# Decay attention stage: one projection each for queries and keys, with the rotated partner made by a partition swap instead of a second projection

**Trace summary.** The page is one execution under the profiler, slowest core; times in us unless marked ns, Lnnn a source line. Parts: engine busy times, 40 slices in busy tenths (PEclk is TensorE's granted clock), DMA queues, the critical chain, the costliest instruction groups (busy, mean ns, idle before and its releaser), DMA issues. The chain is left out here.

```text
span 5149.8 us, 78105 instructions
## 1 busy us (share of the span) xinstructions
PE 4454.1 (86%) x25808; PEld 2629.7 (51%) x25808; DVE 3447.9 (67%) x6949; ACT 2330.4 (45%) x3902; POOL 1481.1 (29%) x1300
## 2 busy tenths in 40 slices
PE   3888768999999999999668888899996888799998
PEld 1444555666666666666553333455553222255655
DVE  4666568999999999999565666344444777634443
ACT  1434216787877777778202333222221655512221
POOL 2211016666666656665113223000001110000000
PEclk9999879999999999999778999899997999989999
DMA  2222100000000000000111111100001211110000
GB/s 57 49 45 42 40 31 3 3 3 4 5 3 3 3 6 4 3 3 1 41 38 48 39 47 46 43 5 3 4 2 30 49 36 37 19 45 5 2 4 17
DMA packets 106306, 111.77 MB, mean 22 GB/s; under 512 B 11544, under 2 KB 90588, under 8 KB 105952
## 3 DMA queue, kind: packets, MB, share of 16 engines
q1 hardware_dynamic: 105968, 107.37, 8.6%
HBM read 70.11 MB, written 22.54 MB: 18 GB/s over the span
## 5 line engine op out<-in xcount | busy, mean ns | idle before, releaser
L926 DVE TENSOR_REDUCE maxima<-max_bank 128x2 f32<-128x1024 f32 (+2 forms) x576 | 667.9, 1162 | 416.4 <-PE max_bank L631 415.8
L792 ACT ACTIVATE probs<-score_bank 128x1024 f32<-128x1024 f32 (+1 forms) x576 | 563.5, 978 | 824.4 <-PE score_bank L671 823.1
L1184 ACT ACTIVATE silu<-gate_bank 128x512 f32<-128x512 f32 (+1 forms) x432 | 257.3, 596 | 921.5 <-PE up_bank L1126 921.5
L1856 POOL TENSOR_TENSOR g<-knorm,e_tab 128x512 f32<-128x512 f32 (+3 forms) x512 | 560.1, 1125 | 250.5 <-ACT knorm L1730 250.3
L126 POOL TENSOR_TENSOR rstd<-var_eps,minus_half 128x4 f32<-128x4 f32 x72 | 72.8, 1011 | 1902.9 <-DVE var_eps L121 1902.9
L1204 DVE TENSOR_TENSOR hidden<-up_bank,silu 128x512 f32<-128x512 f32 (+1 forms) x432 | 296.6, 690 | 471.1 <-ACT silu L1184 467.0
L1431 PE MATMUL proj_bank<-xT,pack 128*128 128x512 f32 x1024 | 513.2, 618 | 49.8 <-ACT v L1724 36.7
L1125 PE MATMUL gate_bank<-xcur,wg 128*128 128x512 f32 (+1 forms) x864 | 459.4, 614 | 43.4 <-DVE hidden L1204 37.8
L1215 DVE SCALAR_TENSOR_TENSOR x<-down_bank,gates,x 128x128 f32 (+1 forms) x1088 | 306.9, 344 | 250.1 <-PE down_bank L1111 212.0
L1126 PE MATMUL up_bank<-xcur,wu 128*128 128x512 f32 (+1 forms) x864 | 455.3, 609 | 0.0
L1111 PEld LDWEIGHTS down_bank<-wd,hidden 128*128 128x128 f32 (+1 forms) x3456 | 406.0, 191 | 64.7 <-issue 64.7
(11 more groups left out here) (201 smaller groups left out, 7616.5 us busy)
## 6 DMA issues: line engine op xcount, KB each, us to landing
xcur<-xT SPq DMA_DIRECT2D x56, 256.0 KB, 2.3
q<-g_scratch SPq DMA_DIRECT2D x96, 128.0 KB, 2.9
a_scratch<-parts SPq DMA_DIRECT2D x16, 384.0 KB, 2.5
k<-a_scratch SPq DMA_DIRECT2D x96, 64.0 KB
q<-a_scratch SPq DMA_DIRECT2D x96, 64.0 KB
g_scratch<-parts SPq DMA_DIRECT2D x16, 384.0 KB, 2.5
v_scratch<-parts SPq DMA_DIRECT2D x16, 384.0 KB, 4.0
k<-v_scratch SPq DMA_DIRECT2D x96, 64.0 KB
```

What stands on the lines that cost most here:

```text
L792: nc.scalar.activation(probs[:, (g * NS + o) % SLOTS, :, 0:width], score_bank[:, o % SP_, :, 0:width], ACT.Exp, scale=cfg.scale).then_inc( ...
L926: nc.vector.tensor_reduce(out, found, AX_X, ALU.max).then_inc(max_free, 1)
L1856: last = nc.gpsimd.tensor_tensor(part(g[:, m % 2], i), knorm[:, 0:WIDTH[i]], part(e_tab[:, parity(m)], i), ALU.mult)
```

**Old kernel.**

| | before |
|---|---|
| time, median of 3 (lowest to highest) | 5154.53 us (5143.93 to 5157.39) |
| the profiled execution's own time | 5151.38 us |
| span of the profiled execution | 5149.8 us |
| busy over the span | PE 86%, DVE 67%, ACT 45%, POOL 29% |
| busy from 1600 to 1700 us, inside the decay stage | PE 91.96, DVE 90.03, ACT 78.39, POOL 61.13 of 100 us; granted clock 0.97 |
| start of the first addition of key terms (L1554) in nine successive steps, that of the first being the sixth step of a head (b = 5) | 1699.77, 1711.99, 1725.44, 1737.66, 1749.69, 1761.91, 1779.18, 1791.22, 1805.41 us |

**Task.**

```python
q, k, v = (cproj(Wq), cproj(Wk), cproj(Wv))          # complex: real half, imaginary half
om = jnp.concatenate([omega, -omega], axis=-1)
ang = t[:, None, None] * om[None]
phase = jax.lax.complex(jnp.cos(ang), jnp.sin(ang))
qr = q * phase[None]
kr = k * phase[None]
E = jnp.exp(jnp.clip(-mu[:, None, None] * dt[None], MIN_EXP, 0.0))
s = jnp.einsum('bihd,bjhd->bhij', qr, jnp.conj(kr)).real
maha = jnp.maximum(qn[..., None] + (E * E)[None] * kn[:, :, None, :] - 2.0 * E[None] * s, 0.0) / V[None]
logits = coef * jnp.log1p(maha / nu[None, :, None, None]) - 0.5 * DH_ * jnp.log(V)[None]
A = jax.nn.softmax(jnp.where(causal[None, None], logits, -jnp.inf), axis=-1)
out = jnp.einsum('bhij,bjhd->bihd', A.astype(v.dtype), v)
```

**Modification.** The queries and the keys of an item are projected once. ACT copies the projection, scaled, from PSUM to SBUF (`crossed`); two SBUF-to-SBUF transfers of 64 partitions each write it to `swapped` with its halves exchanged; DVE multiplies the projection in PSUM by the cosines (`straight`), after ACT's copy; POOL multiplies `swapped` by the sines in place and then adds `straight`. The order of the PE's and of ACT's work within a step is changed too. On ACT the copy of the queries comes first, then the exponentials, the square of the keys, the values and so on. The weights loaded per head are halved.

```diff
--- before.py
+++ after.py
@@ -1273,9 +1273,9 @@
     TAIL = 4
-    ITEMS = (("q", 1), ("q_swap", 1), ("knorm", 1), ("v", 1), ("k", 2), ("k_swap", 2))
-    AHEAD = (("k", 0), ("k_swap", 0), ("q", 0), ("q_swap", 0), ("knorm", 0), ("v", 0), ("k", 1), ("k_swap", 1))
-    PACKED = ("k", "k_swap", "q", "q_swap")
+    ITEMS = (("q", 1), ("v", 1), ("k", 2), ("knorm", 1))
+    AHEAD = (("k", 0), ("q", 0), ("knorm", 0), ("v", 0), ("k", 1))
+    PACKED = ("k", "q")
     TWO_PI = 6.283185307179586
     C1 = 6.28125
     C2 = float(np.round((TWO_PI - C1) * 2**21) / 2**21)
...
@@ -1307,7 +1307,10 @@
     def at(n, idx):
-        return idx % 2, (len(AHEAD) + n * len(ITEMS)) // 2 + idx // 2, len(AHEAD) + n * len(ITEMS) + idx + 1
+        first = len(AHEAD) + idx
+
+        left_out = 1 if isinstance(n, int) and n == FINAL - 2 and idx == 3 else 0
+        return first % 2, n * (len(ITEMS) // 2) + first // 2, n * len(ITEMS) + first + 1 - left_out
     def ahead(idx):
         return idx % 2, idx // 2, idx + 1
...
@@ -1331,7 +1334,7 @@
         neg_mu, amp, coef, lnv_coef, mu_recip = (sb(n, [P, H]) for n in ("neg_mu", "amp", "coef", "lnv_coef", "mu_recip"))
         shifts, shift = sb("shifts", [P, 2, H]), sb("shift", [P, 2, 2])
         k_shift, q_shift = shifts[:, 0, :], shifts[:, 1, :]
-        parts = sb("parts", [P, 2, 2, T])
+        straight, crossed, swapped = sb("straight", [P, 2, T]), sb("crossed", [P, 2, T]), sb("swapped", [P, 2, T])
         q, k = sb("q", [P, 2, T]), sb("k", [P, 4, T])
         qsq, ksq = sb("qsq", [P, T]), sb("ksq", [P, T])
         knorm, g = sb("knorm", [P, T]), sb("g", [P, 2, TOTAL])
@@ -1401,13 +1404,30 @@
             sp.dma_start(wv_all, w["pack"][:, :, 4, :].rearrange("h c n -> c h n")).then_inc(S["values_loaded"], 16)
             sp.dma_start(wo_all, w["wo"].rearrange("h c n -> c h n")).then_inc(S["values_loaded"], 16)
             for h in range(2):
-                sp.dma_start(pack[:, h], w["pack"][h][:, 0:4, :]).then_inc(pack_ready[h], 16)
-            with sp.Fori(0, H // 2 - 1) as i:
-                for p in range(2):
-                    h = i * 2 + p
-
-                    sp.wait_ge(S["proj_full"], at((h + 1) * B - 2, 1)[2])
-                    sp.dma_start(pack[:, p], w["pack"][ds(h + 2, 1)].rearrange("a c m n -> (a c) m n")[:, 0:4, :]).then_inc(pack_ready[p], 16)
+                sp.dma_start(pack[:, h], w["pack"][h][:, 0:4:2, :]).then_inc(pack_ready[h], 16)
+
+            def swap(n, which):
+
+                crossed_done, swapped_done = (S[("q" if which else "k") + tail] for tail in ("_crossed", "_swapped"))
+                sp.wait_ge(crossed_done, n + 1)
+                sp.dma_start(swapped[0:DH, which, :], crossed[DH:P, which, :]).then_inc(swapped_done, 16)
+                sp.dma_start(swapped[DH:P, which, :], crossed[0:DH, which, :]).then_inc(swapped_done, 16)
+
+            def step(n, m, h, b):
+                if exists(n + 1):
+                    swap(n + 1, 1)
+                if exists(n + 2):
+                    swap(n + 2, 0)
+                if b == B - 1 and not (isinstance(h, int) and h >= H - 2):
+
+                    p = parity(m)
+                    sp.wait_ge(S["proj_full"], at(n, 0)[2])
+                    sp.dma_start(pack[:, p], w["pack"][ds(h + 2, 1)].rearrange("a c m n -> (a c) m n")[:, 0:4:2, :]).then_inc(pack_ready[p], 16)
+
+            swap(0, 0)
+            swap(0, 1)
+            swap(1, 0)
+            pipeline(sp, step)
         @block.tensor
         def _(pe):
...
@@ -1486,13 +1507,13 @@
                             project(at(n, idx), what, *item_of(n, m, h, b, off))
                 old, done, nxt = (item_of(n, m, h, b, off)[:2] for off in (-2, -3, 1))
-                items(0, 1, 2, 3)
+                items(0, 1)
+                if exists(n - 3):
+                    values(*done)
                 if exists(n - 2):
                     turn_probs(*old, (3,), 0)
                     turn_probs(*old, (2,), 1)
-                if exists(n - 3):
-                    values(*done)
-                items(4, 5)
+                items(2, 3)
                 if exists(n - 2):
                     turn_probs(*old, (1, 0), 0)
                 if exists(n + 1):
@@ -1536,16 +1557,18 @@
                 const_chain.inc(instruction)
                 const_chain.settle(dve)
-            def rotate(swap_place, n, m, h, b, which):
+            def rotate(place, n, m, h, b, which):
                 p = parity(m)
+                bank = place[0]
+                name, times = ("q", -2.0) if which else ("k", 1.0)
                 if which == 0 and b == 0:
                     dve.wait_ge(S["phase_ready"], h + 1)
-                wait(dve, "q_rotated" if which else "k_rotated", n)
-                for sw in range(2):
-                    dve.wait_ge(S["proj_full"], swap_place[2] - 1 + sw)
-                    nc.vector.scalar_tensor_tensor(parts[:, which, sw, :], proj_bank[:, sw, :], -2.0 if which else 1.0,
-                                                   (sin if sw else cos)[:, p, :], ALU.mult, ALU.mult).then_inc(proj_free[sw], 1)
+
+                dve.wait_ge(S[name + "_crossed"], n + 1)
+                wait(dve, name + "_rotated", n)
+                nc.vector.scalar_tensor_tensor(straight[:, which, :], proj_bank[:, bank, :], times, cos[:, p, :],
+                                               ALU.mult, ALU.mult).then_inc(proj_free[bank], 1)
             def key_terms(n, m):
@@ -1638,7 +1661,7 @@
                 if exists(n - 3):
                     sums(*item_of(n, m, h, b, -3)[:2])
                 if exists(n + 1):
-                    rotate(at(n, 1), *item_of(n, m, h, b, 1), 1)
+                    rotate(at(n, 0), *item_of(n, m, h, b, 1), 1)
                 if exists(n):
                     if b == 0:
                         dve.wait_ge(S["v_ready"], h + 1)
@@ -1648,7 +1671,7 @@
                 if exists(n - 1):
                     logits(*item_of(n, m, h, b, -1))
                 if exists(n + 2):
-                    rotate(at(n, 5), *item_of(n, m, h, b, 2), 0)
+                    rotate(at(n, 2), *item_of(n, m, h, b, 2), 0)
                 if exists(n - 3):
                     add_outputs(*item_of(n, m, h, b, -3))
                 if exists(n - 1):
...
@@ -1714,6 +1737,14 @@
                     act.wait_ge(S["k_rotated"], n + 1)
                     nc.scalar.activation(ksq[:, :], k[:, m % 4, :], ACT.Square).then_inc(S["k_squared"], 1)
+            def copy_projection(place, n, which):
+                bank, _, up_to = place
+                name, times = ("q", -2.0) if which else ("k", 1.0)
+                act.wait_ge(S["proj_full"], up_to)
+
+                wait(act, name + "_swapped", n * 32)
+                nc.scalar.activation(crossed[:, which, :], proj_bank[:, bank, :], ACT.Copy, scale=times).then_inc(S[name + "_crossed"], 1)
+
             def take(place, what, n, m, h, b):
                 bank, _, up_to = place
                 act.wait_ge(S["proj_full"], up_to)
@@ -1780,20 +1811,24 @@
                 wanted, p = tables_wanted(h), 1 - parity(m)
                 nxt, old = item_of(n, m, h, b, 1), item_of(n, m, h, b, -2)
                 if exists(n + 1):
-                    squares(*nxt[:2], 0)
+                    copy_projection(at(n, 0), n + 1, 1)
                 if exists(n - 2):
                     exponentials(*old[:2])
                 if wanted and b == 3:
                     decays(h + 1, p)
+                if exists(n + 1):
+                    squares(*nxt[:2], 0)
+                    take(at(n, 1), "v", *nxt)
                 if exists(n - 2):
                     take_turned(*old[:2], 0)
                     take_turned(*old[:2], 1)
                 if exists(n + 1):
-                    take(at(n, 2), "knorm", *nxt)
+                    take(at(n, 3), "knorm", *nxt)
                     squares(*nxt[:2], 1)
-                    take(at(n, 3), "v", *nxt)
                 if exists(n - 2):
                     take_turned(*old[:2], 2)
+                if exists(n + 2):
+                    copy_projection(at(n, 2), n + 2, 0)
                 if wanted and b == 3:
                     phases(h + 1, p)
                 if exists(n):
...
@@ -1835,14 +1873,19 @@
         @block.gpsimd
         def _(pool):
-            def rotated(swap_place, n, m, which):
-
-                bank, before, _ = swap_place
+            def rotated(place, n, m, which, head):
+
+                bank, before, _ = place
+                name = "q" if which else "k"
+                pool.wait_ge(S["phase_ready"], head + 1)
+                pool.wait_ge(S[name + "_swapped"], n * 32 + 32)
+                nc.gpsimd.tensor_tensor(swapped[:, which, :], swapped[:, which, :], sin[:, parity(m), :], ALU.mult).then_inc(S[name + "_sines"], 1)
                 pool.wait_ge(proj_free[bank], before + 1)
+                pool.wait_ge(S[name + "_sines"], n + 1)
                 wait(pool, "s_full", (n - (1 if which else 3)) * 2)
```

(29 more changed lines are left out.)

**Outcome.** The kernel now needs 4.1% more time.

The changed kernel takes 5367.08 us (median of 4, 5354.43 to 5367.41) against 5153.24 us (median of 4, 5143.93 to 5157.39): a ratio of 1.0406, with a 95% interval from 1.0388 to 1.0424. It is 4% slower; the forecast of slower was right in its direction, but 5367 us lies above the range of 5090 to 5280.

The account below looks back on a forecast made before the run. An ACT and PE loop of some 11.9 us was to bound plain steps; a head of 105.6 - 1.6 + 5.4 = 109.4 us, times 16, adds 60 us, softened a little by hidden DVE table work: 5200 us, range 5090 to 5280.

Parts of the forecast that it names:

- the forecast of slower: Whole kernel: predicted at 5200 us, range 5090 to 5280, with a chance of 0.57 for slower.
- The loop of the plain step: Decay stage, steps without table work: a loop over ACT and PE sets 11.7 us, some 11.9 with handovers; gain 0.1 to 0.3.
- The clock: PE terms of that loop: key norms 1.1 us, query norms to next projection 3.05, projection 1.05; no clock change mentioned.
- The steps with table work: Steps 1, 2 and 3 of a head: POOL's angles cost about 2.8 and 0.6 us more, ACT's decay table about 2.
- ACT and POOL as sums: Busy time per step in the decay stage: ACT rises from 10.4 to 11.7 us, POOL from 8.1 to 10.7.
- The way to a gain: Plain steps: if ACT and POOL run ahead through their queues, a head settles at about 100 us, kernel near 5060; faster 0.29.

**Why the time is longer, and which step of the prediction failed.**

**The main cause is in two parts: the PE's clock, and POOL's table work now standing in the queries' way, which delays the PE and lowers its clock too.** The change makes the kernel 4.06% slower (5367.1 against 5153.2 us), and all of it lies in the decay stage. The stage from its first to its last addition of key terms, in the profiled executions, with the granted clock over it and the time that the PE spent at half clock by the clock's records:

| kernel | stage, us | granted clock | at half clock, us |
|---|---|---|---|
| before | 1667.2 | 0.97 | 88.7 |
| changed | 1881.2 | 0.85 | 582.5 |
| changed, PE's waits filled with repeated matmuls | 1776.0 | 0.95 | 170.7 |
| changed, waits filled, next head's angles left out | 1595.8 | 1.00 | 10.2 |
| before, next head's angles left out | 1607.0 | 1.00 | 3.4 |

With the PE's waits filled by useless matmuls the whole kernel is 2.01% slower (5251.9 us), so about half of the loss is time that the PE lost to a halved clock outside the two steps of a head that follow POOL's angle work. With the ten POOL operations per head for the next angles left out as well it takes 5075.2 us, ratio 0.9837; the kernel before without the same operations takes 5102.0 us, ratio 0.9894. So the angles cost the stage 60 us in the kernel before and 180 us in the changed one with its waits filled: 120 us more. With the waits filled and the angles left out of both kernels, the change is worth a gain of some 0.6%.

**The loop of the plain step: right, at full clock.** A head is eight steps of the pipeline, 0 to 7, and a plain step is one without table work. The prediction held that a plain step would be set by a loop over ACT and PE of some 11.9 us: query copy, exponentials, key square, value copy, key norms, their copy, query square, query norms, scores, next query projection. Steps at full clock took 11.87 us, and with the PE's waits filled 12.01 to 12.02 us in five of six, against 12.05 to 12.15 before. Without any transfer between the halves plain steps still took 13.56 us at the low clock, and six of them took 79.7 us both with and without POOL's product with the sines, so the transfers and POOL's products are indeed off the loop there. In the kernel with the waits filled the queries are rotated 6.3 us after their copy began (2526.80 to 2533.12 us), where 6.5 had been estimated.

**The clock: this step failed.** The prediction kept every PE term of the loop at the lengths of the trace before, taken at full clock, though it took 2 us of work per item off the PE and its own sums (10.2 us of PE work in a step of 11.9) left it idle. The relieved PE waited 0.46 us for ACT's value copy and 0.97 us for its query square, and behind these waits its clock went to 0.5 of full speed, 1.2 GHz, in four of six plain steps of the last head; in the two others, with the same waits, it stayed at 2.4 GHz. At that level a whole score group took 4.62 us instead of 2.40. A plain step whose clock averaged 0.87 took 13.56 us, with the same ACT and DVE work as the one of 11.87. The PE's busy time, which was to fall to 10.2 us a step, was 12.5 us on the mean of a head, against 12.4 before: the matmuls taken out were made up for by slower ones. The profile before had the price in it. Its step 2 took 14.21 us in a head in which the PE waited 1.81 us and the clock stayed up, and 18.84 us in one in which it waited 3.13 us and the clock averaged 0.82 (columns: stretch, its length, busy us of PE, PEld, DVE, ACT and POOL with their instructions, granted clock, DMA share, GB/s):

```profile
1127.77:1141.98 14.21, 11.84 (x65) 8.15 (x64) 13.77 (x26) 10.13 (x20) 11.39 (x10) 1.00 0.01 1
1654.78:1673.62 18.84, 15.71 (x66) 10.19 (x64) 13.01 (x27) 13.22 (x31) 11.70 (x10) 0.82 0.00 1
```

In the second of these steps the clock was at half for 6.8 us, so at most 3.4 us of the 4.6 between them are its own doing.

The Trainium skill, in "TensorE: Matmul & The Clock Gate" under "A second HAM failure mode: psum-queue depth-cycling", describes a kernel in which short idle times between groups of matmuls, and not waits for transfers, made the clock swing between its two levels. This trace agrees: the clock went down behind waits of 0.46 and 0.97 us in most plain steps, and stayed up in all of them when repeated matmuls took the first wait away and cut the second to 0.31 us.

**The steps with table work: right in kind, sized too small.** The prediction put 2.8 us more on step 1, 0.6 on step 2 and 2 on step 3. They lost 4.9, 0.8 and 4.3 us. In step 1 of one head POOL's first four angle operations push the query's sine product to 1768.83 us and its sum to 1771.35, so that the PE waits 4.63 us for the square; then the scores run at the low clock. Of step 1 the record gives both shares: 17.9 us with the waits filled, 15.3 to 15.7 us when longer fillers also kept the clock up, 11.9 us without the angles. So the late queries cost it about 3.5 us, and the low clock behind them about 2.5. In step 3 ACT makes the decay and sine tables (14.85 us of ACT work in one such step of 16.75, at a clock of 0.80); that ACT bounds this step is read from its busy time, and no run left these tables out. The head, forecast at 109.4 us, took 119.6: these three steps lost 10.0 us instead of 5.4, and the other five lost 3.7 where the forecast had a gain of 1.6 us over the head.

**ACT and POOL as sums: about right, without effect.** As means over the eight steps of a head, ACT's busy time rose from 10.5 to 11.4 us (11.7 had been forecast) and POOL's from 8.3 to 10.5 (10.7). In a plain step at full clock ACT was busy 10.8 us of 11.9 and POOL 7.9 us, so neither bounds it by its sum.

**The way to a gain was named, and did not come.** The prediction gave a way to 5060 us: it supposed that ACT and POOL would run ahead in plain steps and a head settle at about 100 us. In the full kernel the head took 119.6 us. A head of 100.75 us was reached only with the PE kept busy and the angles left out.

**What stays open.** A sine product that followed POOL's angle operations took 2.39 to 2.61 us, where it takes 1.27 elsewhere; no run tested why. How the loss in step 2 divides between the late queries and the low clock behind them is not settled: with longer fillers it became 2.4 us longer and its clock fell all the same. The change also reordered the work of PE and ACT within a step, and no run separates this from the exchange of the halves.

**What to carry to other kernels.**

Work taken off a full PE may be no gain if the next limit makes it wait: first find the loop that will then set the step, and if it leaves the PE idle in every round (here waits of 0.46 and 0.97 us were enough), work out the PE's terms of that loop at the low clock too. An engine with time to spare on average (POOL at 71%) still delays the path if its periodic work runs ahead of an urgent operation in program order; look at the step that holds this work, not at the mean. When a change loses, fill the PE's waits with repeated work: a kernel that gets faster by doing more points at the clock, and the granted clock of the same stretch confirms it. Too long a filler costs time itself.

**What the runs showed of the hardware.**

More matmuls made the same kernel 115 us faster: of two waits in every plain step repeated matmuls took the one of 0.46 us away and cut the other from 0.97 to 0.31 us, and the time at half clock in the stage fell from 582.5 to 170.7 us. At half clock a group of eight score matmuls took 4.62 us instead of 2.40. A wait does not always bring the clock down: of two successive steps with the same waits of 0.46 and 0.97 us one ran at 1.00 throughout and took 11.87 us, the other at 0.87 and took 13.56. Exchanging two halves of 64 partitions by two transfers of 128 KB takes 2.3 us from issue to landing at the median, and about 3.0 us from the end of ACT's copy to the start of POOL's product; without them a plain step at the low clock was just as long (13.56 us). POOL's four products of key norms and decays, untouched by the change, took 475.0 us over the kernel instead of 560.1; no run tested why.
